# The fourth norm, the gates and the small experts of a two-layer transformer kernel, from three stages to one in token rows

## The chip, the core and the metric

The kernel runs on one core of one Trainium2 chip. The metric is the time of one execution on the device in microseconds, the median of several runs. Engines are named as in the profile: PE is TensorE's matmul, PEld its weight load, DVE is VectorE, ACT is ScalarE, POOL is GpSimd, SP is SyncE, whose queue (SPq) issues DMAs.

## The reference, cut to what matters

4096 tokens of 256 values pass attention, a mixture of 64 experts, a scan layer (called mamba here) and a mixture of 8 small experts. Only the end of it is touched, where x is the sum so far:

```
m = mean(x); v = var(x); xn = (x - m) / sqrt(v + 1e-5)      # the fourth norm
logits = xn @ gate_w                                         # [token, 8]
topv, topi = top_k(logits, 2);  w = softmax(topv)
u = xn @ Wu[e];  v = xn @ Wv[e]                              # 8 experts of 64 columns
s = silu(u) * v;  Y = s @ Wo[e]
x = x + sum over the two chosen experts of w * Y
```

All products are f32. All 8 experts are computed for all tokens; the gates of those not chosen are zero.

## The kernel before

A program of stages. Each stage has its own tiles and semaphores and ends in a barrier over all engines (`Stage.__exit__`). T is 4096, P 128, D 256 (KD = 2 parts of 128), CH 512 tokens a chunk, NCH 8 chunks, TT 32 tiles of 128 tokens, E2 8 experts of R2 = 64 columns, so 512 hidden columns (KR = 4 parts of 128). The sum x lives in SBUF as `x_t`, columns of x on the partitions and tokens along the row.

The last instruction of the mamba stage is a DVE add into `x_t` (L1976). Behind it come three stages:

- **ln4** (`layernorm`, L66 to L182; the same function serves the first norm and does not change). PE takes the mean of each chunk with a matrix of 1/256 (L136), DVE subtracts it into `xn` (L163), ACT squares (L178), PE sums the squares to rows (L143), ACT takes the root (L182), DVE the reciprocal (L167), PE spreads it over the partitions (L151), DVE multiplies (L171).
- **sgate** (`small_gates`). PE makes the logits with a tile of tokens as the weights and `w_gate`'s 8 columns streaming (L2026), 64 products. Then DVE ranks, ACT takes the exponential, DVE normalises, PE turns the gates to rows (L2034) and ACT copies them to `gate_rows` (L2043).
- **small** (`small_layer`). For each chunk and each of the 4 parts m of the hidden columns PE multiplies u and v (L2127, 512 tokens streaming) and spreads the gates (L2129), ACT takes silu (L2145), DVE multiplies twice (L2158, L2161); then PE makes the output (L2135), DVE adds it to `x_t` (L2166) and SP stores the chunk (L2111), 512 KB. The loops are hardware loops (`Fori`).

An f32 product is two matmul instructions on PE in the trace, each with its weight load, so "x4" stands for two products (k = 0, 1); a transpose is one.

Other places that the prediction names: in the experts stage PE turns two blocks (L1285), makes six products of 128 streaming columns (L1297) and two of 256 (L1306, L1307). In the attention's tail PE turns four blocks (L1086) and makes eight products of 64 columns with a tile of tokens as the weights (L1097); DVE runs `bn_stats` (L789) and the choice of the top 8 of 64 logits (`max`, L803, `match_replace`, L806, the comparison, L808). Attention and mamba load the table that holds both logarithm and exponential by hand at their start (L956, L1788).

## Time and profile before

| | |
|---|---|
| median of 3 runs | 4662.27 us (4660.63 to 4669.66) |
| the profiled execution's own time | 4662.15 us |
| its span, first to last instruction | 4660.4 us |
| mean granted TensorE clock | 0.923 |
| PE busy | 3890.5 us, 83% |
| DVE busy | 3056.5 us, 66% |
| ACT busy | 2308.8 us, 50% |
| the last instruction of mamba ends at | 4346.15 us |
| the three stages that change, with the end of the span | 314.25 us |

Busy shares are means over all stages, most of which are not touched. Times in the rows are from the span's start. A granted clock of 1.00 is 2.4 GHz, 0.50 is 1.2 GHz. A busy time of PE counts the fill of its pipeline with each group, so the spacing of starts is what a product costs in a stream.

### The profile page before, as it was taken

How to read it: one execution, taken by the hardware profiler on the slowest of the kernel's cores; microseconds unless marked ns; L12 is line 12 of the kernel's file. 1: busy time of each engine (PE TensorE's matmuls, PEld its weight loads, DVE VectorE, ACT ScalarE, POOL GpSimd, SP SyncE). 2: the span in 40 equal slices, each digit the busy share in tenths (PEclk: the TensorE clock that was granted, in tenths of full speed). 3: DMA queues.
4: the chain of work that ended last, by engine and by line, in shares of the span. 5: the costliest groups of instructions: out<-in, count | busy, mean ns of one | idle time of the engine just before them, and what ended most of it. 6: DMA issues, size and time to landing. Idle time of an engine off the chain costs nothing. (4 is left out here: it accounts for less than half of the span.)

```text
span 4660.4 us, 61407 instructions
## 1 busy us (share of the span) xinstructions
PE 3890.5 (83%) x19743; PEld 1920.3 (41%) x19750; DVE 3056.5 (66%) x3772; ACT 2308.8 (50%) x4695; POOL 2292.8 (49%) x2655
## 2 busy tenths in 40 slices
PE   8799999999999999539999997555677777776789
PEld 2333333333333333239888886222223323332333
DVE  5578778878888788334333332555599999999322
ACT  4477777777777777414333332222344444443111
POOL 2445454353223122067777776642577777776000
PEclk8899999999999999869999998677789999998799
DMA  5533222231211212149999997331111111111000
GB/s 191 166 95 86 60 76 76 53 79 42 76 44 46 74 48 49 34 141 339 328 324 328 324 320 225 144 115 56 63 41 43 39 39 43 43 41 41 6 27 23
DMA packets 237726, 511.31 MB, mean 110 GB/s; under 512 B 48649, under 2 KB 114079, under 8 KB 231188
## 3 DMA queue, kind: packets, MB, share of 16 engines
q1 hardware_dynamic: 193764, 397.79, 27.5%
q0 software_dynamic: 43664, 109.80, 7.4%
q8 instruction: 156, 2.56, 0.2%
q14 instruction: 142, 1.16, 0.1%
HBM read 411.20 MB, written 104.60 MB: 111 GB/s over the span
## 5 line engine op out<-in xcount | busy, mean ns | idle before, releaser
L764 DVE TENSOR_REDUCE attn_part_max<-attn_score_q 128x2 f32<-128x1024 f32 (+1 forms) x1152 | 1298.1, 1162 | 304.8 <-PE attn_score_q L1007 202.5
L906 ACT ACTIVATE attn_prob<-attn_score 128x512 f32<-128x512 f32 (+3 forms) x2304 | 1158.6, 566 | 392.4 <-PE attn_score L1045 388.1
L1045 PE MATMUL attn_score<-attn_q_rows,attn_k_rows 99*128 99x512 bf16 (+3 forms) x2304 | 745.3, 365 | 4.1 <-ACT attn_prob L906 4.1
L1908 POOL TENSOR_TENSOR mb_gain<-mb_dtx,mb_b_row 128x2048 f32<-128x2048 f32 x128 | 579.2, 4525 | 272.9 <-DVE mb_h L1954 245.9
L1954 DVE TENSOR_TENSOR_SCAN mb_h<-mb_decay,mb_last,mb_gain 128x512 f32<-128x512 f32 x512 | 617.7, 1265 | 73.1 <-POOL mb_gain L1908 27.9
L1063 PE MATMUL attn_acc<-attn_prob,attn_v_all 128*32 128x512 f32 (+3 forms) x4608 | 624.2, 569 | 6.7 <-DVE attn_part_max L764 4.1
L1838 ACT ACTIVATE mb_decay<-mb_dt,mb_a_col 128x512 f32<-128x512 f32 x512 | 350.0, 686 | 416.0 <-DVE mb_h L1954 413.2
L1007 PE MATMUL attn_score_q<-attn_k_rows,attn_q_rows 96*128 96x512 bf16 x1792 | 534.7, 379 | 10.7 <-DVE attn_v_all L755 6.2
L1766 PE MATMUL mb_ps_y<-mb_ch,mb_ident 128*128 128x512 f32 x1024 | 539.1, 677 | 1.9 <-DVE mb_ch L1962 1.9
L1297 PE MATMUL exp_ps_h<-exp_x_k,exp_w_gu 128*128 128x128 f32 x3840 | 483.1, 276 | 3.1 <-DMA exp_w_dn<-in_down 3.1
L1045 PEld LDWEIGHTS attn_score<-attn_q_rows,attn_k_rows 99*128 99x128 bf16 x2304 | 216.2, 96 | 649.7 <-ACT attn_prob L906 415.5
L1297 PEld LDWEIGHTS exp_ps_h<-exp_x_k,exp_w_gu 128*128 128x128 f32 x3840 | 455.2, 193 | 4.7 <-DMA exp_w_dn<-in_down 4.6
L1261 DVE TENSOR_TENSOR exp_h_a<-exp_act_a,exp_ps_h 128x128 f32<-128x128 f32 x320 | 92.2, 288 | 456.3 <-ACT exp_act_b L1233 453.5
L659 POOL TENSOR_SCALAR_AFFINE_SELECT attn_prob<-attn_prob 128x128 f32<-128x128 f32 x512 | 131.2, 292 | 500.7 <-ACT attn_prob L906 500.4
L1208 POOL DMA_INDIRECT y_rows<-exp_y,exp_to_row x320 | 325.2, 1016 | 102.8 <-issue 71.7
L1202 POOL DMA_INDIRECT exp_rows<-x_rows,exp_from_row x320 | 309.3, 967 | 105.4 <-issue 83.0
L1766 PEld LDWEIGHTS mb_ps_y<-mb_ch,mb_ident 128*128 128x128 f32 x1024 | 224.8, 220 | 250.8 <-issue 244.0
L1962 DVE TENSOR_TENSOR mb_ch<-mb_h,mb_ps_c 128x2048 f32<-128x2048 f32 x128 | 292.8, 2288 | 11.8 <-DVE mb_h L1954 0.5
L1758 PE MATMUL mb_ps_c<-mb_c_part,mb_sel 96*128 96x512 bf16 x128 | 53.1, 415 | 283.0 <-DVE mb_ch L1962 280.4
L730 POOL DMA_INDIRECT slot_meta<-attn_meta,attn_slot x256 | 250.8, 980 | 67.7 <-issue 55.5
L1232 ACT ACTIVATE exp_act_a<-exp_ps_h 128x128 f32<-128x128 f32 x320 | 88.7, 277 | 391.5 <-PE exp_ps_h L1297 389.9
L1007 PEld LDWEIGHTS attn_score_q<-attn_k_rows,attn_q_rows 96*128 96x128 bf16 x1792 | 172.9, 98 | 164.0 <-DVE attn_part_max L764 12.1
(258 smaller groups left out, 5045.9 us busy)
## 6 DMA issues: line engine op xcount, KB each, us to landing
exp_w_gu<-in_gate_up SPq DMA_DIRECT2D x320, 512.0 KB
csin_got<-y_rows POOLq DMA_DIRECT2D x32, 1024.0 KB
mb_b_row<-b_rows SPq DMA_DIRECT2D x128, 256.0 KB
exp_w_dn<-in_down SPq DMA_DIRECT2D x320, 64.0 KB
num_rows<-attn_acc_sb SPq DMA_DIRECT2D x128, 128.0 KB
attn_half<-num_rows SPq DMA_DIRECT2D x32, 512.0 KB, 5.6
qk_rows<-qkv_part SPq DMA_DIRECT2D x32, 384.0 KB
attn_q_rows<-qk_rows SPq DMA_DIRECT2D x128, 96.0 KB
```

The source lines that it names most:

```text
L764: dve.tensor_reduce(part_max[:, p % PART_RING, 2 * a:2 * a + 2, q:q + 1], score_q[:, item % 2, :, 0:width], AX_X, ALU.max).then_inc(max_ta ...
L906: act.activation(prob[:, s % 2, r, lo:CH], score[:, item % 3, lo:CH], ACT.Exp, scale=DH ** -0.5).then_inc(score_taken, 1)
L1007: mm = pe.matmul(out, lhs, k_rows[0:ROWS, k0:k0 + CH], start=True, stop=True)
L1045: pe.matmul(score[:, item % 3, lo:CH], k_rows[0:ROWS + 3, k0:k0 + P], q_rows[0:ROWS + 3, p % Q_RING, lo:CH], start=True, stop=True).then_i ...
L1063: mm = pe.matmul(acc[32 * r:32 * r + 32, lo:CH], v_all[:, 4 * q + r, c:c + 32], prob[:, s % 2, r, lo:CH], start=(q == 0 and j > 0), stop=( ...
L1202: pool.indirect_dma_start(out=rows[:, t % RING, :], out_offset=None, in_=xn_dram, in_offset=bass.IndirectOffsetOnAxis(from_row[:, t:t + 1], 0)
L1208: pool.indirect_dma_start(out=yt_dram, out_offset=bass.IndirectOffsetOnAxis(to_row[:, t:t + 1], 0), in_=y[:, t % RING, :], in_offset=None, ...
L1297: mm = pe.matmul(ps_h[:, u, m * P:(m + 1) * P], w_gu[:, v, at:at + P], x_k[:, u, k, :], start=(k == 0), stop=(k == KD - 1))
L1766: mm = pe.matmul(ps_y[:, m, :], ident[:], ch[:, g % 2, m, :], start=(n == 0), stop=(n == NS - 1))
L1838: act.activation(decay[:, i % 2, :], dt[:, c % 2, m, :], ACT.Exp, scale=a_col[:, m, n:n + 1]).then_inc(decay_ready, 1)
L1908: pool.tensor_tensor(gain[:, g % 2], dtx[:, c % 2], b_row[:, g % RING, :].unsqueeze(1).to_broadcast([P, KI, CH]), ALU.mult).then_inc(gain_ ...
L1954: dve.tensor_tensor_scan(h[:, m, :], decay[:, i % 2, :], gain[:, g % 2, m, :], last[:, n, m:m + 1], ALU.mult, ALU.add).then_inc(h_ready, 1)
```

## The change

One stage does the work of three. `x_t` itself, not a normed copy, is the weight operand of all products of the first layer. The mean goes out of the weights: `column_mean` makes the mean of each column of a weight matrix, `center` subtracts it, so that x times the centred matrix is (x - mean) times the old one. The factor 1 / std comes in later as a scale per token: in the silu, in the exponentials, and in the gates (for v). Products come out with tokens on the partitions: each tile of 128 tokens streams all 512 hidden columns (`product_u`, `product_v`). `turn` transposes x to rows for the statistics (`bn_stats`, `bn_aggr`) and for the sum, `turn_made` transposes the gated product back, `product_o` gives output rows, and the output is stored by rows, 1 KB each. The program of the stage is written out, without hardware loops. The host's transposition of the output falls away.

```
-def small_gates(nc, w, xn, gate_rows):
...
-def small_layer(nc, w, xn, gate_rows, x_t, out):
...
+def small_experts(nc, w, x_t, out):
+    TPC = CH // P
+    ROWS = 3
+    HALF = TPC // 2
...
+        rows = s.sb("rows", [P, ROWS, TPC, D])
+        silu = s.sb("silu", [P, 2, KR * P])
+        gated = s.sb("gated", [P, 2, KR * P])
+        made = s.sb("made", [P, 2, KR * P])
+        hid = s.sb("hid", [P, 2, KR, P])
+        ps_u = s.ps("ps_u", [P, 2, KR * P])
+        ps_v = s.ps("ps_v", [P, KR * P])
+        ps_h = s.ps("ps_h", [P, KR * P])
+        ps_o = s.ps("ps_o", [P, 2, D])
+        ps_t = s.ps("ps_t", [P, HALF, D])
+        ps_l = s.ps("ps_l", [P, CH])
...
+        def stores(c):
+            return [(0, TPC)] if c < NCH - 1 else [(0, HALF), (HALF, HALF + 1), (HALF + 1, TPC)]
...
+                sp.dma_start(ident[:], w["ident"]).then_inc(ident_in, 16)
+                sp.dma_start(w_gate[:], w["gate1"]).then_inc(gate_in, 16)
+                sp.dma_start(w_u[:], w["w_u"]).then_inc(u_in, 16)
+                sp.dma_start(w_v[:], w["w_v"]).then_inc(v_in, 16)
+                sp.dma_start(w_o[:], w["w_o2"]).then_inc(o_in, 16)
+                for c in range(NCH):
+                    for a, b in stores(c):
+                        sp.wait_ge(added, c * TPC + b)
+                        sp.dma_start(out[c * CH + a * P:c * CH + b * P, :].rearrange("(i p) d -> p i d", p=P),
+                                     rows[:, c % ROWS, a:b, :]).then_inc(out_stored[c % ROWS], 16)
+                for v in range(ROWS):
+                    sp.wait_ge(out_stored[v], 16 * sum(len(stores(c)) for c in range(v, NCH, ROWS)))
...
+                def column_mean(ps, wt):
+                    for k in range(KD):
+                        mm = pe.matmul(ps, ones[:], wt[:, k, :], start=(k == 0), stop=(k == KD - 1))
+                    return mm
+                def turn(c, n):
+                    j = 2 * c + n
+                    if j >= 1:
+                        pe.wait_ge(rows_copied, j)
+                    for a in range(HALF):
+                        i = c * TPC + n * HALF + a
+                        for k in range(KD):
+                            mm = pe.transpose(ps_t[:, a, k * P:(k + 1) * P], x_t[:, k, i * P:(i + 1) * P], ident[:])
+                    mm.then_inc(turned, 1)
+                def logit(c):
+                    pe.wait_ge(gate_centered, 1)
+                    if c >= 1:
+                        pe.wait_ge(logits_copied, c)
+                    for a in range(TPC):
+                        i = c * TPC + a
+                        for k in range(KD):
+                            mm = pe.matmul(ps_l[:, a * E2:(a + 1) * E2], x_t[:, k, i * P:(i + 1) * P], w_gate[:, k, :],
+                                           start=(k == 0), stop=(k == KD - 1))
+                    mm.then_inc(logits_ready, 1)
+                def product_u(i):
+                    pe.wait_ge(u_centered, 1)
+                    if i >= 2:
+                        pe.wait_ge(silu_ready, i - 1)
+                    for k in range(KD):
+                        mm = pe.matmul(ps_u[:, i % 2, :], x_t[:, k, i * P:(i + 1) * P], w_u[:, k, :], start=(k == 0),
+                                       stop=(k == KD - 1))
+                    mm.then_inc(u_ready, 1)
+                def product_v(i):
+                    pe.wait_ge(v_centered, 1)
+                    if i >= 1:
+                        pe.wait_ge(made_ready, i)
+                    for k in range(KD):
+                        mm = pe.matmul(ps_v[:], x_t[:, k, i * P:(i + 1) * P], w_v[:, k, :], start=(k == 0), stop=(k == KD - 1))
+                    mm.then_inc(v_ready, 1)
+                def turn_made(i):
+                    pe.wait_ge(made_ready, i + 1)
+                    if i >= 1:
+                        pe.wait_ge(hid_ready, i)
+                    for k in range(KR):
+                        mm = pe.transpose(ps_h[:, k * P:(k + 1) * P], made[:, i % 2, k * P:(k + 1) * P], ident[:])
+                    mm.then_inc(hid_turned, 1)
+                def product_o(i):
+                    pe.wait_ge(hid_ready, i + 1)
+                    if i >= 1:
+                        pe.wait_ge(added, i)
+                    for k in range(KR):
+                        mm = pe.matmul(ps_o[:, i % 2, :], hid[:, i % 2, k, :], w_o[:, k, :], start=(k == 0), stop=(k == KR - 1))
+                    mm.then_inc(o_ready, 1)
+                pe.wait_ge(ident_in, 16)
+                turn(0, 0)
+                pe.wait_ge(const_ready, 2)
+                pe.wait_ge(gate_in, 16)
+                column_mean(ps_l[:, 0:E2], w_gate).then_inc(gate_mean, 1)
+                turn(0, 1)
+                pe.wait_ge(u_in, 16)
+                column_mean(ps_u[:, 0, :], w_u).then_inc(u_mean, 1)
+                logit(0)
+                pe.wait_ge(v_in, 16)
+                column_mean(ps_v[:], w_v).then_inc(v_mean, 1)
+                pe.wait_ge(o_in, 16)
                 for i in range(TT):
+                    c, a = divmod(i, TPC)
+                    product_u(i)
+                    if c + 1 < NCH and a < 2:
+                        turn(c + 1, a)
+                    if i >= 1:
+                        turn_made(i - 1)
+                    product_v(i)
+                    if c + 1 < NCH and a == 1:
+                        logit(c + 1)
+                    if i >= 1:
+                        product_o(i - 1)
+                turn_made(TT - 1)
+                product_o(TT - 1)
...
+                def copy_rows(c, n):
+                    act.wait_ge(turned, 2 * c + n + 1)
+                    if c >= ROWS:
+                        act.wait_ge(out_stored[c % ROWS], 16 * (c // ROWS))
+                    act.activation(rows[:, c % ROWS, n * HALF:(n + 1) * HALF, :], ps_t[:], ACT.Copy).then_inc(rows_copied, 1)
+                def copy_logits(c):
+                    act.wait_ge(logits_ready, c + 1)
+                    if c >= 1:
+                        act.wait_ge(less_ready, c)
+                    act.activation(logits[:], ps_l[:, 0:TPC * E2].rearrange("p (i e) -> p i e", i=TPC), ACT.Copy
+                                   ).then_inc(logits_copied, 1)
+                def inverse_std(c):
+                    act.wait_ge(moments_ready, TPC * (c + 1))
+                    act.activation(log_var[:], moments[:, :, 1], ACT.Ln, bias=eps[:]).then_inc(log_ready, 1)
+                    act.wait_ge(log_ready, c + 1)
+                    if c >= 2:
+                        act.wait_ge(gates_ready, c - 1)
+                    act.activation(rstd[:, c % 2, :], log_var[:], ACT.Exp, scale=-0.5).then_inc(rstd_ready, 1)
+                def exponentials(c):
+                    act.wait_ge(less_ready, c + 1)
+                    act.wait_ge(rstd_ready, c + 1)
+                    for a in range(TPC):
+                        ins = act.activation(ex[:, a, :], less[:, a, :], ACT.Exp, scale=rstd[:, c % 2, a:a + 1])
+                    ins.then_inc(ex_ready, 1)
+                def silu_u(i):
+                    c, a = divmod(i, TPC)
+                    act.wait_ge(u_ready, i + 1)
+                    act.wait_ge(rstd_ready, c + 1)
+                    if i >= 2:
+                        act.wait_ge(gated_ready, i - 1)
+                    act.activation(silu[:, i % 2, :], ps_u[:, i % 2, :], ACT.Silu, scale=rstd[:, c % 2, a:a + 1]).then_inc(silu_ready, 1)
+                def copy_hid(i):
+                    act.wait_ge(hid_turned, i + 1)
+                    if i >= 2:
+                        act.wait_ge(o_ready, i - 1)
+                    act.activation(hid[:, i % 2], ps_h[:].rearrange("p (k t) -> p k t", k=KR), ACT.Copy).then_inc(hid_ready, 1)
+                act.wait_ge(const_ready, 2)
+                copy_rows(0, 0)
+                copy_rows(0, 1)
+                copy_logits(0)
+                inverse_std(0)
+                exponentials(0)
+                for i in range(TT):
+                    c, a = divmod(i, TPC)
+                    silu_u(i)
+                    if c + 1 < NCH and a < 2:
+                        copy_rows(c + 1, a)
+                    if i >= 1:
+                        copy_hid(i - 1)
+                    if c + 1 < NCH and a == 1:
+                        copy_logits(c + 1)
+                    if c + 1 < NCH and a == 2:
+                        inverse_std(c + 1)
+                        exponentials(c + 1)
+                copy_hid(TT - 1)
...
+                def center(wt, ps, mean_ready):
+                    dve.wait_ge(mean_ready, 1)
+                    width = wt.shape[2]
+                    return dve.tensor_tensor(wt[:], wt[:], ps.unsqueeze(1).to_broadcast([P, KD, width]), ALU.subtract)
+                def row_stats(c, n):
+                    dve.wait_ge(rows_copied, 2 * c + n + 1)
+                    for a in range(n * HALF, (n + 1) * HALF):
+                        dve.bn_stats(stats[:, a, :], rows[:, c % ROWS, a, :]).then_inc(stats_ready, 1)
+                def row_moments(c):
+                    if c >= 1:
+                        dve.wait_ge(log_ready, c)
+                    for a in range(TPC):
+                        dve.wait_ge(stats_ready, c * TPC + a + 1)
+                        dve.bn_aggr(moments[:, a, :], stats[:, a, :]).then_inc(moments_ready, 1)
+                def choose(c):
+                    at = 9 * c
+                    dve.wait_ge(logits_copied, c + 1)
+                    if c >= 1:
+                        dve.wait_ge(ex_ready, c)
+                        dve.wait_ge(gate_step, 4 * c)
+                    for a in range(TPC):
+                        dve.max(top[:, a, :], logits[:, a, :]).then_inc(top_step, 1)
+                    dve.wait_ge(top_step, at + TPC)
+                    dve.memset(top[:, :, 2:], 3.0e38).then_inc(top_step, 1)
+                    dve.wait_ge(top_step, at + TPC + 1)
+                    for a in range(TPC):
+                        dve.match_replace(less[:, a, :], top[:, a, :], logits[:, a, :], -3.0e38).then_inc(top_step, 1)
+                    dve.wait_ge(top_step, at + 9)
+                    dve.tensor_tensor(chosen[:], logits[:], less[:], ALU.not_equal).then_inc(gate_step, 1)
+                    dve.wait_ge(gate_step, 4 * c + 1)
+                    dve.tensor_tensor(less[:], logits[:], top[:, :, 0:1].to_broadcast([P, TPC, E2]), ALU.subtract).then_inc(less_ready, 1)
+                def gate_weights(c):
+                    dve.wait_ge(ex_ready, c + 1)
+                    if c >= 2:
+                        dve.wait_ge(gated_ready, (c - 1) * TPC)
+                    dve.tensor_tensor(chosen[:], chosen[:], ex[:], ALU.mult).then_inc(gate_step, 1)
+                    dve.wait_ge(gate_step, 4 * c + 2)
+                    dve.tensor_reduce(ex_sum[:, 0, :], chosen[:], AX_X, ALU.add).then_inc(gate_step, 1)
+                    dve.wait_ge(gate_step, 4 * c + 3)
+                    dve.reciprocal(ex_sum[:, 1, :], ex_sum[:, 0, :]).then_inc(gate_step, 1)
+                    dve.wait_ge(gate_step, 4 * c + 4)
+                    dve.tensor_tensor(ex_sum[:, 2, :], ex_sum[:, 1, :], rstd[:, c % 2, :], ALU.mult).then_inc(scale_ready, 1)
+                    dve.wait_ge(scale_ready, c + 1)
+                    dve.tensor_tensor(gates[:, c % 2], chosen[:], ex_sum[:, 2, :].unsqueeze(2).to_broadcast([P, TPC, E2]),
+                                      ALU.mult).then_inc(gates_ready, 1)
+                def weigh(i):
+                    c, a = divmod(i, TPC)
+                    dve.wait_ge(silu_ready, i + 1)
+                    dve.wait_ge(gates_ready, c + 1)
+                    dve.tensor_tensor(gated[:, i % 2, :].rearrange("p (e r) -> p e r", e=E2),
+                                      silu[:, i % 2, :].rearrange("p (e r) -> p e r", e=E2),
+                                      gates[:, c % 2, a, :].unsqueeze(2).to_broadcast([P, E2, R2]), ALU.mult).then_inc(gated_ready, 1)
+                def times_v(i):
+                    dve.wait_ge(v_ready, i + 1)
+                    dve.wait_ge(gated_ready, i + 1)
+                    if i >= 2:
+                        dve.wait_ge(hid_turned, i - 1)
+                    dve.tensor_tensor(made[:, i % 2, :], gated[:, i % 2, :], ps_v[:], ALU.mult).then_inc(made_ready, 1)
+                def add(i):
+                    c, a = divmod(i, TPC)
+                    row = rows[:, c % ROWS, a, :]
+                    dve.wait_ge(o_ready, i + 1)
+                    dve.tensor_tensor(row, row, ps_o[:, i % 2, :], ALU.add).then_inc(added, 1)
+                center(w_gate, ps_l[:, 0:E2], gate_mean).then_inc(gate_centered, 1)
+                row_stats(0, 0)
+                center(w_u, ps_u[:, 0, :], u_mean).then_inc(u_centered, 1)
+                row_stats(0, 1)
+                row_moments(0)
+                choose(0)
+                center(w_v, ps_v[:], v_mean).then_inc(v_centered, 1)
+                gate_weights(0)
+                for i in range(TT):
+                    c, a = divmod(i, TPC)
+                    weigh(i)
+                    times_v(i)
+                    if i >= 1:
+                        add(i - 1)
+                    if c + 1 < NCH:
+                        if a < 2:
+                            row_stats(c + 1, a)
+                        if a == 1:
+                            row_moments(c + 1)
+                            choose(c + 1)
+                        if a == 3:
+                            gate_weights(c + 1)
+                add(TT - 1)
...
-        with nc.sbuf_tensor("xn4", [P, KD, T], F32) as xn:
-            layernorm(nc, "ln4", w, x_t, xn)
-            small_experts(nc, w, xn, x_t, out)
+        small_experts(nc, w, x_t, out)
...
-    out = nc.dram_tensor("out_x", (P, KD, T), F32, kind="ExternalOutput").ap()
+    out = nc.dram_tensor("out_x", (T, D), F32, kind="ExternalOutput").ap()
```

## Rows read from the trace of the kernel before

**Rows 1.** Windows: length, busy us (instructions), PEclk, DMA share, GB/s.

```profile
4346.20:4393.20 47.00, 40.53 (x80) 11.97 (x80) 26.50 (x26) 11.09 (x11) 0.24 (x2) 0.86 0.00 1
4393.20:4442.00 48.80, 33.25 (x160) 30.05 (x160) 10.98 (x39) 6.37 (x10) 0.00 (x0) 0.54 0.01 2
4442.00:4448.60 6.60, 0.00 (x0) 0.00 (x0) 0.00 (x0) 1.28 (x1) 0.00 (x0) 0.71 0.65 241
4448.60:4660.40 211.80, 206.48 (x448) 80.35 (x448) 54.29 (x80) 28.09 (x39) 0.00 (x0) 0.99 0.05 20
```

**Rows 2.** The chain that ended last, its last pieces: start, length, what.

```profile
4643.35 1.92 PE small_ps_u L2127 x4
4645.27 1.72 PE small_ps_v L2127 x4
4646.98 1.05 PE small_ps_g L2129 x2
4648.03 7.08 PE small_ps_o L2135 x16
```

**Rows 3.** Windows of PE alone: length, busy, granted clock, DMA share, GB/s.

```profile
4395.50:4423.00 27.50, 27.45 (x128) 0.50 0.00 1
4455.00:4650.00 195.00, 195.00 (x427) 1.00 0.05 19
```

**Rows 4.** Timeline where mamba ends: start, length, engine, line, instruction.

```profile
4345.46 0.69 DVE L1976 TENSOR_TENSOR x_t<-x_t,mb_misc 128x512 f32<-128x512 f32 x1 [3.79 <-PE mb_misc L1748]
4347.02 0.33 SPq L120 DMA_DIRECT2D ln_to_row<-in_to_row  x1
```

**Rows 5.** Timeline of PE in the experts stage, one step.

```profile
2802.60 0.40 PE L1285 MATMUL exp_ps_x<-exp_ident,exp_rows 128*128 128x128 f32 x2
2802.84 1.50 PE L1297 MATMUL exp_ps_h<-exp_x_k,exp_w_gu 128*128 128x128 f32 x12
2804.18 0.60 PE L1306 MATMUL exp_ps_y<-exp_w_gu,exp_h_a 128*128 128x256 f32 x2
2804.61 0.59 PE L1307 MATMUL exp_ps_y<-exp_w_dn,exp_h_b 128*128 128x256 f32 x2
```

**Rows 6.** Timelines of the attention's tail: transposes, the group behind them, logits.

```profile
660.90 0.66 PE L1086 MATMUL attn_score<-attn_ident,x_t 128*128 128x128 f32 x4
661.49 1.07 PE L1063 MATMUL attn_acc<-attn_prob,attn_v_all 128*32 128x512 f32 x8
...
353.50 2.00 PE L1097 MATMUL attn_score<-attn_w_gate,attn_half 128*128 128x64 f32 x16
```

**Rows 7.** Timelines at the starts of sgate and small.

```profile
4393.64 0.42 SPq L2019 DMA_DIRECT2D sgate_ident<-in_ident  x1
...
4395.48 6.78 PE L2026 MATMUL sgate_ps<-sgate_w_gate,xn 128*128 128x8 f32 x31 [4.22 <-DMA sgate_ident<-in_ident]
...
4448.62 3.45 PE L2127 MATMUL small_ps_u<-xn,small_w_u 128*128 x4 [7.82 <-DMA small_spread<-in_spread]
```

**Rows 8.** Groups by line and form: count, busy us, mean ns.

```profile
L1811 ACT ACTIVATE mb_mag<-mb_misc,mb_bias 128x512 f32<-128x512 f32 x28 | 19.2, 687 | 70.2 <-PE mb_misc L1731 70.2
L2158 DVE TENSOR_TENSOR small_prod<-small_silu,small_ps_v 128x512 f32<-128x512 f32 x32 | 22.0, 688 | 125.3 <-ACT small_silu L2145 125.3
L789 DVE BATCH_NORM_STATS2 attn_stats<-attn_half 128x6 f32<-128x256 f32 x32 | 11.2, 413 | 1.9 <-ACT attn_half L924 1.9
```

**Rows 9.** Timeline of DVE, first and last of the attention's choice of 8.

```profile
359.58 0.60 DVE L803 MAX8 attn_top<-attn_logits 128x8 f32<-128x64 f32 x4
...
360.98 0.42 DVE L808 TENSOR_TENSOR attn_chosen<-attn_logits,attn_replaced 128x256 bf16<-128x256 f32 x1
```

**Rows 10.** Timeline of ACT around one table load in small.

```profile
4622.48 0.60 ACT L2145 ACTIVATE small_silu<-small_ps_u 128x512 f32<-128x512 f32 x1 [4.09 <-PE small_ps_g L2129]
4623.09 1.28 ACT L2145 ACT_TABLE_LOAD   x1
```

**Rows 11.** Timeline of DVE, the last add.

```profile
4655.24 1.28 DVE L2166 TENSOR_TENSOR x_t<-x_t,small_ps_o 128x512 f32 x2 [5.13 <-PE small_ps_o L2135]
```

213 lines of the change are left out of this document (58 added, 155 removed).

## The prediction

> **What bounds the kernel now.** I read the windows of the three stages first. From mamba's last add to the end of the span are 314.2 us: 47.0 in ln4, 48.8 in sgate, 6.6 in which small waits for its weights, 211.8 in small [rows 1]. See that PE is busy 206.5 of the last 211.8 us, but only 73.8 of the 95.8 before. So small is bound by PE, and the two stages ahead of it by hand-overs and by the clock.
>
> Then the chain that ended last: in small it is PE alone. One part m of a chunk is u 1.92, v 1.72, g 1.05, four times, then the output 7.08 [rows 2]: 4 x 4.69 + 7.08 = 25.8 us a chunk, where 0.2 of every u and of every g is a weight load that did not hide. The clock: 1.00 in small, but 0.50 for the 27.5 us in which PE makes the logits, although it is busy throughout [rows 3]. At 0.50 the same four instructions of 512 columns take 3.45 us [rows 7] against 1.72.
>
> **What goes.** All of ln4 and sgate, both barriers behind them, and in small the 64 instructions of g with their unhidden loads (32 x 1.05, and 0.2 at each u: some 40 us). Mamba and all before it stay.
>
> **What comes: PE's work.** By tile of 128 tokens, at the full clock:
>
> - `product_u`, `product_v`: each two products of 512 streaming columns, four instructions, 1.72 us as v's in a stream [rows 2]. 32 x 3.44 = 110.1. The weights are now tiles of x, but of the same 128x128.
> - `product_o`: four products of 256 columns. In the experts' stage two instructions of 256 columns take 0.43 (2804.18 to 2804.61) [rows 5], so eight take 1.74. 31 in the loop, 53.9.
> - `turn_made`: four transposes. In attention four take 0.59 until the next group starts (660.90 to 661.49) [rows 6]; in the experts' stage two take 0.24 [rows 5], which would make it 0.48. I take 0.59, since here too other groups stand around each. 31 x 0.59 = 18.3.
> - `turn`: the same four transposes, 14 in the loop, 8.3.
> - `logit`: 16 instructions of 8 columns per chunk. The nearest at full clock are 16 of 64 columns with a tile of tokens as weights, 2.0 us [rows 6]; sgate's at 0.50 took 27.5 / 128 = 0.215 each [rows 3], half of which is 0.107 and would give 1.72. I take 1.9. Seven in the loop, 13.3.
>
> Sum of the loop: 203.9 us. That is 6.4 a tile, 25.5 a chunk, as much as small's 25.8: the transposes and logits cost what g and its loads did. The gain is ln4 and sgate, less a longer start.
>
> **What lies beside it.** DVE per chunk: weigh and times_v at 0.69 each, four times [rows 8]; adds and `bn_stats` at 0.41 (256 elements), four each [rows 8]; the choice at most 1.8 plus two small operations (359.58 to 361.40 for 64 logits a tile, here 8) [rows 9], 2.1; `bn_aggr` and the gates, nine short ones, I estimate at 1.8 from the 0.15 spacing of the four `max`. Sum 12.7 of 25.5. ACT: silu 0.69 with a scale per token (L1811, the nearest with an operand per partition [rows 8]), copies 0.60, table loads at 1.28 [rows 10]; some 12 of 25.5. Both are half idle, so it is a question of order.
>
> In a tile, from the start of `product_u(i)`: u ends at 1.7, silu runs 2.0 to 2.7 (0.3 us for each hand-over from PE), the copy of the hidden block is done at 3.3, and `product_o(i-1)` wants it at 1.72 + 0.59 + 1.72 = 4.0. `turn_made(i-1)` wants made(i-1), which was ready 0.9 us before the tile began. Each has slack. The narrow place is a = 3. In the tile before it ACT stops for `inverse_std` and `exponentials`. In time from the start of tile a = 2, DVE has added and done the statistics at 2.2 and the choice at 4.3. The stage sets no table, so I count a load for Ln, one for Exp, one back to Silu: ACT is through with the exponentials near 7.4 and has Silu's table at 8.7. u of tile a = 3 is there at 6.04 + 1.72 = 7.5; silu is done at 9.4, and the copy that `product_o` wants near 9.8 is done at about 10.2 to 10.8. A stall of 0.4 to 1.0, say 0.7, seven times: 5 us. With one load fewer, or the last load run ahead of its wait, it is nothing.
>
> Behind the waiting copy nothing else is queued that PE wants before the next u; behind `choose`, which blocks DVE until the logits are copied, stand the weigh and times_v of tile a = 2, done at 5.9, wanted at 7.8. The stores go by SP, whose queue has nothing else; a chunk's rows are reused two chunks later, some 25 us after their store is issued.
>
> *A rule beside this row.* The Trainium skill (ScalarE: Activation LUTs, What ACT_TABLE_LOAD costs) says that a switch of tables costs 1.28 us and a drain of 1.38 more. The trace agrees on the load, 1283 ns, and shows no drain ahead of it: the load starts 0.01 us behind the silu [rows 10]. With the drain, two or three switches would push the copy 2.8 to 4.1 us further, and the end by 20 to 29 us.
>
> **The start.** Mamba's add ends at 4346.15; SP issued the first DMA of the next stage at 4347.02 [rows 4]. `ident` is now the first; in sgate PE started 1.84 behind its issue [rows 7], so at 4348.9. PE has stood for 3.5 us by then (small's first four instructions, 7.8 us behind the last work, took 3.45 [rows 7]), and I take the low clock: `turn(0,0)` 1.2, the copy and its hand-over 0.9, `turn(0,1)` 1.2 give 4352.1. The means of u at 3.45 [rows 7] give 4355.6, 16 logits at 0.215 4359.0, the means of v 1.7 to 3.4, 4361. The three weight tiles have landed by then (in small, 6.2 us after the first issue [rows 7]). `center` of v stands on DVE behind the choice of chunk 0 and is done near 4364, when `product_v(0)` wants to start: 1 us for that and for first products at the low clock. The loop so starts at 4362 in effect. With the full clock all along, 4357.
>
> **The end.** Behind the loop `turn_made` 0.59, hand-over and copy 0.9, `product_o` 1.74, hand-over and add 0.7. Before, the last add ended at 4656.5 and the span at 4660.4, 3.9 later [rows 11], with 512 KB to store; now it is 128 KB, I take 2.9. Together 6.9.
>
> **Sum.** 4362 + 203.9 + 5 + 6.9 = 4577.8 as the end of the span, 82.6 less than 4660.4. The profiled execution's own time was 1.75 us over its span and at 4662.15 it is the median of the runs (4662.27): 4579.5.
>
> **The rivals.**
>
> - *ACT or the clock takes some of it back.* The copy at a = 3 comes later than I count, because ACT's queue is in order and the table loads stand in it: 7 times 2 to 4 us in place of 0.7, the time 4589 to 4603. Or the logits bring the clock down as in sgate: they are 1.9 us of short products in the middle of long ones, and if 4 to 7 us of each chunk then run at 0.50, it loses 2 to 3.5, 14 to 25 in all, 4593 to 4604. For it: rows 3. Against it: mamba's PE work is interrupted as well, and small at a busy 195 of 195 us never fell. Chance together 0.23. *Beside it:* the Trainium skill (TensorE: Matmul & The Clock Gate, A second HAM failure mode) tells of a kernel whose short PE idles between groups made the clock swing; this is that mechanism, and no row of before shows it in this stage.
> - *Less is saved than any of this, but something:* several waits a tile of which I see none, 1 to 2 us each, 4604 to 4645. Chance 0.06.
> - *Slower: the tile becomes a ring.* PE's queue is in order and `ps_v` and `ps_h` are single, so if made(i) were not ready a tile ahead, PE would stand for the whole round trip: u 1.72, v 1.72, hand-over 0.3, times_v 0.69, transposes 0.59, hand-over and copy 0.9, output 1.74 = 7.7 a tile, with turns and logits 267, and the statistics, choice, loads and gates of a chunk in the open, some 9 us seven times: 330 instead of 209, and the time 4701. It decides once the loop takes over 291 us, 9.1 a tile. Against it: the order puts product_o and the next u between v(i) and `turn_made(i)`, 3.5 us for the 1.0 that is needed. Chance 0.02.
> - *Better:* the start at the full clock, no stall, transposes at 0.48: 4357 + 199 + 6.9 + 1.75 = 4565. This is the lower end of the likeliest case.
> - *No change within the 0.2% (9 us) that a measurement of this kernel can tell* needs 83 us to be lost and no more: 0.01.
>
> **The numbers.** Likeliest, chance 0.68: PE-bound, 4564 to 4589, with 4579.5. The range goes to the top of the second case, 4603. Faster by over 0.2%: 0.97; within: 0.01; slower: 0.02.
>
> **What would show it.** Right: one stretch from 4346 to about 4578, PE's first transposes at 4349, the first long `small_ps_u` of the loop near 4362; then 6.4 us a tile with four `small_ps_u` instructions 1.72 apart; DVE's wait for PE long in total, PE's for DVE near zero; a wait of PE for ACT's copy of `small_hid` in every fourth tile only; three table loads a chunk, each 1.28. Wrong: a granted clock under 1.00 in the windows of the loop; PE idle ahead of `turn_made` (a ring); `small_ps_o` above 1.74 for eight; transposes above 0.59 for four, each 0.1 us of which is worth 4.5 us in the loop; logits above 1.9.

## The result: 102.8 us less, 20 us more than forecast

| | before | changed kernel |
|---|---|---|
| median of the runs | 4662.1 us (4660.63 to 4669.66, 4 runs) | 4559.33 us (4558.79 to 4563.58, 4 runs) |
| profiled execution, its span | 4660.4 | 4561.9, own time 4563.58 |
| mamba's last add ends | 4346.15 | 4344.16 |
| from there to the end of the span | 314.2 | 217.7 |

The ratio is 0.9778 (95% interval 0.9763 to 0.9794). The forecast was 4579.5, the range 4564 to 4603: the direction was right, and the time lies 4.7 us under the range.

Below, the *stage's width* is the last line of this table, read from a kernel's own profiled execution. I judge edits by it: they leave what is ahead of it as it was (e7 and e8 apart, which move one matrix out of mamba's own storage), yet mamba's end alone fell anywhere from 4342.1 to 4352.3 in the 14 executions profiled for this study, so whole times can't tell 3 us. The stage itself repeats closely: in the changed kernel and the five edits that share its start (e1, e2, e3, e4, e6) `product_u(0)` begins 12.92 to 12.99 us behind mamba's end, and from `product_u(0)` to the last `turn_made` e1, e2 and e9 each take 195.63 us.

**Windows of the changed kernel:** the start, the loop, its middle, the end. Columns: window, length, then busy us (instructions) of PE, PEld, DVE, ACT, POOL, the granted clock, the DMA share, GB/s.

```profile
4344.20:4357.10 12.90, 9.98 (x36) 6.46 (x37) 4.20 (x24) 1.89 (x5) 0.24 (x2) 0.74 0.37 129
4357.10:4553.00 195.90, 195.26 (x788) 124.33 (x787) 84.15 (x297) 84.00 (x152) 0.00 (x0) 1.00 0.06 21
4375.00:4550.00 175.00, 174.36 (x705) 111.47 (x704) 73.13 (x258) 73.46 (x134) 0.00 (x0) 1.00 0.07 22
4553.00:4562.00 9.00, 4.88 (x22) 3.46 (x20) 1.55 (x4) 0.60 (x1) 0.00 (x0) 1.00 0.09 29
```

One stretch stands where four stood [rows 1]. PE is busy 195.3 of 195.9 us at 1.00, DVE and ACT 84 each. The ring and the clock that swings are both absent.

**Timeline of the start:** start, length, engine, line, instruction, and in brackets the idle time ahead and what ended it.

```profile
4343.47 0.69 DVE L1976 TENSOR_TENSOR x_t<-x_t,mb_misc 128x512 f32<-128x512 f32 x1 [3.79 <-PE mb_misc L1748]
...
4346.76 0.74 PE L2108 MATMUL small_ps_t<-small_ident,x_t 128*128 128x128 f32 x4 [3.33 <-DMA small_ident<-in_ident]
...
4349.73 3.78 PE L2098 MATMUL small_ps_u<-small_w_u,small_ones 128*128 128x512 f32 x4 [0.35 <-DMA small_w_u<-in_w_u]
4353.30 2.19 PE L2118 MATMUL small_ps_l<-small_w_gate,x_t 128*128 128x8 f32 x16
...
4355.35 1.96 PE L2098 MATMUL small_ps_v<-small_w_v,small_ones 128*128 128x512 f32 x4
...
4357.15 1.88 PE L2127 MATMUL small_ps_u<-small_w_u,x_t 128*128 128x512 f32 x4
```

Read durations from start to start: a group's printed length takes in the tail of its last instruction. The means of u take 3.57 us, the same four instructions for v 1.80. Windows of the same start show where the granted clock changed:

```profile
4346.70:4347.00 0.30, 0.24 (x2) 0.24 (x3) 0.00 (x0) 0.00 (x0) 0.00 (x0) 1.00 1.10 73
4347.30:4353.90 6.60, 6.25 (x18) 3.75 (x16) 1.19 (x4) 1.19 (x2) 0.00 (x0) 0.50 0.58 232
4354.10:4357.10 3.00, 3.00 (x17) 2.10 (x17) 2.80 (x21) 0.70 (x3) 0.00 (x0) 1.00 0.03 5
```

PE stood 3.3 us and came back at the full clock; it lost it within the first transposes (0.57 us for the four) and had it again from 4354.1, inside the logits. `product_u(0)` begins 13.0 us behind mamba's end; I had 15.85.

**Timeline of PE in one tile, a = 1:**

```profile
4361.02 1.88 PE L2127 MATMUL small_ps_u<-small_w_u,x_t 128*128 128x512 f32 x4
4362.74 0.60 PE L2108 MATMUL small_ps_t<-small_ident,x_t 128*128 128x128 f32 x4
4363.18 0.60 PE L2144 MATMUL small_ps_h<-small_ident,small_made 128*128 128x128 f32 x4
4363.61 1.88 PE L2136 MATMUL small_ps_v<-small_w_v,x_t 128*128 128x512 f32 x4
```

u takes 1.72 as priced. Four transposes take 0.44 and 0.43, where I had 0.59. The 16 logits that follow take 1.70 (4365.33 to 4367.04), where I had 1.9.

**Timeline of tile a = 3, ACT and PE:**

```profile
4376.05 1.28 ACT L2218 ACT_TABLE_LOAD   x1
...
4376.60 1.88 PE L2136 MATMUL small_ps_v<-small_w_v,x_t 128*128 128x512 f32 x4
...
4377.35 0.69 ACT L2218 ACTIVATE small_silu<-small_ps_u,small_rstd 128x512 f32<-128x512 f32 x1
4377.93 0.59 ACT L2224 ACTIVATE small_hid<-small_ps_h 128x512 f32<-128x512 f32 x1
...
4378.57 1.99 PE L2152 MATMUL small_ps_o<-small_w_o,small_hid 128*128 128x256 f32 x8
```

v ends at 4376.60 + 1.72 = 4378.32 and `product_o` begins at 4378.57: a stall of 0.25, plus 0.1 of a weight load that usually hides. It is the same in all seven chunks that prepare a next one (v takes 1.97 or 1.98 there and 1.72 elsewhere). The silu stood behind its table load, though u, its input, had ended at 4376.32, 1.0 us before the load did.

**Groups and a wait of the changed kernel.** Groups: count, busy us, mean ns, idle ahead. The wait: us in total, times, longest.

```profile
L2144 PE MATMUL small_ps_h<-small_ident,small_made 128*128 128x128 f32 x128 | 19.2, 273 | 0.0
L2199 ACT ACT_TABLE_LOAD x7 | 9.0, 1283 | 0.1
L2203 ACT ACT_TABLE_LOAD x7 | 9.0, 1283 | 0.1
L2218 ACT ACT_TABLE_LOAD x8 | 10.3, 1283 | 0.1
```

```profile
PEld small_ps_o L2152 <- ACT small_hid L2224: 8.8, 14, 0.9
```

Three loads a chunk, no idle time ahead of `turn_made`, and one late operand: `small_hid`. It delays the weight load ahead of `product_o`, and most of the 8.8 us lies under v's products.

### The profile page after: what moved, and what is told of

Its sections match the earlier page's. It is cut to its first block and busy times, and to the rows that moved or that the text cites. A ratio compares the mean times of both kernels' runs of the same rounds, so it can differ in the third digit from the quotient of the medians.

```text
span 4561.9 us, 61932 instructions
## 1 busy us (share of the span) xinstructions
PE 3818.7 (84%) x19906; PEld 1932.4 (42%) x19906; DVE 3055.4 (67%) x3950; ACT 2348.3 (51%) x4792; POOL 2292.5 (50%) x2655
```

## The experiments

Each ran on one chip with the kernel before, whose median there was 4662 to 4668. "Ratio" is to that kernel, with its 95% interval; a "width" comes from one profiled execution.

| run | median us (range) | ratio | width |
|---|---|---|---|
| changed kernel | 4559.33 (4558.79 to 4563.58) | 0.9778 (0.9763 to 0.9794) | 217.7 |
| b1_no_ln4 | 4621.34 (4615.94 to 4624.87) | 0.9906 (0.9889 to 0.9922) | 269.4 |
| b2_no_gates | 4622.02 (4618.1 to 4624.0) | 0.9910 (0.9893 to 0.9926) | 271.9 |
| b3_small_alone | 4569.54 (4567.08 to 4570.26) | 0.9796 (0.9779 to 0.9812) | 220.8 |
| e1_one_set | 4561.68 (4560.67 to 4563.9) | 0.9784 (0.9767 to 0.9800) | 215.2 |
| e2_copy_first | 4561.53 (4558.79 to 4568.89) | 0.9787 (0.9770 to 0.9803) | 215.2 |
| e3_copy_twice | 4571.65 (4569.17 to 4575.53) | 0.9804 (0.9788 to 0.9821) | 225.0 |
| e4_three_turns_less | 4559.88 (4555.95 to 4562.61) | 0.9780 (0.9764 to 0.9796) | 212.1 |
| e6_turns_and_set | 4556.29 (4553.19 to 4559.4, 2 runs) | 0.9767 (0.9747 to 0.9786) | 205.0 |
| e5_logits_first | 4575.65 (4574.05 to 4578.05) | 0.9812 (0.9795 to 0.9828) | 229.3 |
| e7_ident_kept | 4570.93 (4567.04 to 4575.8) | 0.9800 (0.9783 to 0.9816) | 220.8 |
| e8_both | 4567.79 (4562.99 to 4577.61) | 0.9795 (0.9776 to 0.9814) | 218.2 |
| e9_warm_start | 4557.79 (4556.46 to 4567.07) | 0.9767 (0.9748 to 0.9785) | 213.1 |

b1 to b3, e4 and e6 leave work out; they are there to price it.

### Where the 96.5 us of the stages came from: b1, b2, b3

Theory: all of it is the two stages that went, and the new loop costs as much as small's. Rival: what was won there is partly something of the merged stage. All three edit the kernel before. b1 feeds x itself to the gates and to small:

```diff
-            layernorm(nc, "ln4", w, x_t, xn)
-            small_experts(nc, w, xn, x_t, out)
+            small_experts(nc, w, x_t, x_t, out)
```

> The kernel before with the ln4 stage left out; sgate and small read x itself, so nothing is normed. Theory (the gain of the change is that the two stages ahead of small go, each with its whole width in time, since nothing runs beside them): 47 us less, and the logits behind it may start at the full clock for some microseconds, 1 to 3 more: 4611 to 4616. Rival (part of ln4's width is waiting that another stage would take over, weights or barriers): 35 us less or under.

b2 leaves out logits, choice and gates, and fills `gate_rows` with a constant in a stage of its own:

```diff
-        small_gates(nc, w, xn, gate_rows)
+        with Stage(nc, "sgate") as s:
+            with s.block() as block:
+                @block.gpsimd
+                def _(pool):
+                    pool.memset(gate_rows[:], 0.125)
```

> The kernel before with the sgate stage left out; in its place a stage of one fill on POOL sets all gates to 1/8. Theory: 48.8 us less the width of the fill's stage, which I put at 5 to 10 us: 40 to 44 us less, 4618 to 4622, and small as wide as before, 211.8. Rival (the granted clock: small's first products run at the low clock for longer, since PE idles ahead of them): small over 214.

b3 does both; the constant is filled inside small, beside its weights' transfers.

> The kernel before with both ln4 and sgate left out; small reads x itself and gates of 1/8 that POOL fills while the weights load. Theory (the change costs about as much as small alone did: all that norm and gates cost in the new stage was paid by the work of g and its unhidden loads that went): stage width 0.9 to the entry, 6.6 for the weights, 211.8 to 213.3: 219 to 221 us from mamba's end to the end, against 217.7 of the changed kernel; 4564 to 4570. Rival (the new stage is faster than small for another reason, its hidden waits): small alone under 215 or over 224.

The widths are smaller than before's 314.2 by 44.9, 42.4 and 93.4. b2's width and b3's lie where they were expected. b1 is a miss by 2 us: 44.9 and not 47, and its median of 4621.34 lies above the expected 4611 to 4616. The 1 to 3 us that the logits were to gain from a full clock at their start did not come: without ln4 ahead of them they kept the low clock, 27.5 us for 128 instructions as in [rows 3]. PE's timeline of b1:

```profile
4355.65 27.47 PE L2026 MATMUL sgate_ps<-sgate_w_gate,x_t 128*128 128x8 f32 x128 [4.05 <-DMA sgate_ident<-in_ident]
```

There is a second, smaller effect of the clock at the start of small. From the first product of u to the end of the span b2 takes 213.3 us and b3 213.2, against 211.8 in the kernel before, which b2 was expected to keep. In these two the first four instructions of u take 3.57 us and the four of v behind them 2.99 and 2.87, against 1.72 at the full clock; in the kernel before u takes 3.28 and the clock is back when v starts (1.00 from 4452.00).

What follows: the old small without norm and gates is 220.8 us wide, and the new stage, which does norm, logits, choice and gates too, 217.7. From the first product of u to the end of the span b3 takes 213.2 us (4352.19 to 4565.4) and the changed kernel 204.8: g's products and their loads, some 40 us, are replaced by 45 groups of transposes and the logits, 31.5 us. The start takes 5.4 of these 8.4 us back (`product_u(0)` 13.0 us behind mamba's end, against 7.6). So 93 of the 96.5 us are the two stages, as the theory has it, and 3 are the merged stage's own, as the rival has it.

### The loop: is it PE alone? e3, e4, e1, e2, e6

Theory: PE sets the pace, and ACT costs it a few tenths in every fourth tile, where `small_hid` stands behind a table load. Rival: ACT has the slack I gave it, and what is missing on PE is weight loads. e3 doubles the copy:

```diff
+                    act.activation(extra[:], ps_h[:], ACT.Copy)
                     act.activation(hid[:, i % 2], ...
```

> The changed kernel with a second copy of each hidden block on ACT, ahead of the one that product_o waits for: 32 x 0.5 us = 16 us more ACT work, nothing else. Theory (ACT has some 0.7 us of slack in three tiles of four and none in the fourth, behind the table loads): the extra copy is hidden in tiles 0 to 2 of a chunk and comes through in tile 3, once for the exponentials that start later and once for itself: 7 x 1.0 + 0.5 at the end = 7 to 8 us slower. Rival A (ACT sets the pace of every tile): 16 us slower. Rival B (ACT is off the path altogether): 0.5 us slower, at the end alone.

It came out 7.3 us wider, as the theory has it: v at a = 3 takes 2.95 us where it took 1.97, 0.98 more in each of seven chunks. e4 has `turn_made` do one of its four transposes behind the first tile, so that 93 are left out:

```diff
-                    for k in range(KR):
+                    for k in range(KR if i == 0 else 1):
                         mm = pe.transpose(ps_h
```

> The changed kernel, but turn_made turns one of its four blocks (all four only for the first tile), so the output layer gets stale hidden values for the other three; everything else is as it was. It leaves out 31 x 3 transposes. Theory (the loop is bound by PE and a transpose in this stream costs 0.109 us, 0.44 for four, as the changed kernel's trace shows): 10.1 us less PE work; in every fourth tile product_o already waits for ACT's copy, which does not come earlier, so some 2 us of it come back: 7.5 to 10 us faster in the stage. Rival A (a transpose costs 0.15, as I took from the attention's tail): 13.6 us less. Rival B (the transposes lie in waits of PE for the other engines): under 2 us.

A miss: 5.6 us, and neither rival's number. The transposes did go, at 0.11 each (a group of one now runs from 4380.48 to 4380.59), which is 10 us; but PE waits at every a = 3, as its timeline and its wait show:

```profile
4376.50 0.70 PE L2152 MATMUL small_ps_o<-small_w_o,small_hid 128*128 128x256 f32 x2 [0.74 <-ACT small_hid L2224]
```

```profile
PE small_ps_o L2152 <- ACT small_hid L2224: 5.9, 8, 0.7
```

Seven of these eight waits, 5.2 us, are in the loop. From the end of u of tile a = 2 ACT has silu, copy, logarithm, exponentials, silu and copy to do, with three table loads among them, about 8.0 us; PE meanwhile had 0.43 + 1.72 + 1.72 + 1.72 + 0.43 + 1.72, 7.75, of which e4 takes two times 0.33. So over these two tiles of four the engines were level, ACT the longer by 0.25 us, and 7 x 0.66, 4.6 of the 10 us, went into its wait. e1 takes one table load out, by loading ahead of the logarithm the set that also holds the exponential:

```diff
+                    act.preload_act_table_set("natural_log_exp_and_others")
                     act.wait_ge(moments_ready, TPC * (c + 1))
```

> The changed kernel with the table that holds logarithm and exponential loaded by hand ahead of Ln, so that Exp behind it needs no load: 7 loads of 1.28 us fewer. Theory (the only wait of the loop is at the fourth tile of each chunk, 0.25 us of waiting and 0.1 of a weight load that is not hidden, because ACT is late behind three loads): the wait goes, 1.5 to 2.5 us less in the stage. Rival A (a switch costs 1.28 and a further drain of about 1.4 that the rows do not show, so ACT is later than it seems and the wait is from that): no load fewer helps by more, 3 us and above. Rival B (the 0.25 is the semaphore's way and not ACT's lateness): no change.

e2 keeps the loads and changes ACT's order where it matters:

```diff
+                    if a == 3:
+                        copy_hid(i - 1)
                     silu_u(i)
...
-                    if i >= 1:
+                    if i >= 1 and a != 3:
                         copy_hid(i - 1)
```

> The changed kernel with one order changed on ACT: in the fourth tile of a chunk the copy of the hidden block goes ahead of the silu. No work is added or left out. Theory (what product_o waits for there is the silu with its table load, which stands ahead of the copy in ACT's queue): the copy is done some 1.2 us earlier, product_o does not wait, 1.5 to 2.5 us less in the stage, and the later silu is hidden, since weigh and times_v of that tile have over 3 us of slack. Rival (the silu is as urgent as the copy): the stall moves to turn_made of the next tile and the time stays.

Both gave a width of 215.2, 2.5 us less, at the top of what was expected: it is the same stall. (e1 takes out seven loads in the loop but adds one ahead of it, for chunk 0: 16 in the stage in place of 22.) With the stall gone, `product_o` at a = 3 takes 1.72, and in e2 the delay of its weight load shrank from 8.8 us to 2.4:

```profile
PEld small_ps_o L2152 <- ACT small_hid L2224: 2.4, 7, 0.9
```

What is left over PE's own spacing in the loop is 0.09 us at each `product_o` that follows the logits (1.81 in place of 1.72). So the rival of unhidden weight loads is worth 0.6 us and ACT's lateness 2.5.

e6 puts e4 and e1 together, to see whether e4's missing part was this wait.

> The changed kernel with three of four blocks of turn_made left out and with the one table for Ln and Exp loaded by hand, the two edits of e4_three_turns_less and e1_one_set together. Alone they took 5.6 and 2.5 us off the stage's 217.7 us. Theory (a transpose is worth its 0.109 us each, 10.1 in all and 0.3 at the end, but behind it ACT's chain of table loads comes up as the bound of every fourth tile and gave 4 us back): with one load fewer that chain is no bound, so together they take 12.5 to 13, a stage of 204.8 to 205.5 us, more than the sum of the two. Rival (the other 4 us of the transposes lie in waits that have nothing to do with the tables): the two add up, 8.1 less, a stage of 209.6.

12.7 us less than the changed kernel, where the two alone gave 5.6 and 2.5, as forecast. So the transposes are all there once ACT is off the path: 10.1 + 2.5 = 12.6, 0.109 us for each of the 93.

### The logits and the clock: e5

Theory: 16 short products among long ones leave the clock alone, 128 in a row bring it down. Rival: the low clock in sgate [rows 3] came from its idle time before. e5 makes all logits ahead of the loop:

```diff
-                logit(0)
+                all_logits()
...
-                    if c + 1 < NCH and a == 1:
-                        logit(c + 1)
```

> The changed kernel with the logits of all 32 tiles (128 instructions of 8 columns) in one block ahead of the loop in place of 16 there and 16 in each of seven chunks. The same work. Theory (many short products in a row bring the granted clock down, as in sgate, where 128 took 27.5 us at 0.50, while 16 among long products do not): the block takes 22 to 27 us, the first long products behind it run at 0.50 too, and the loop is 12 us shorter: 11 to 17 us slower in all. Rival (the clock goes by whether PE is busy): the block takes 13.7 at the full clock and the total does not change.

11.5 us wider, at the low end of the theory's 11 to 17. The block of 128 in PE's timeline, its window, and two parts of it:

```profile
4353.74 24.21 PE L2115 MATMUL small_ps_l<-small_w_gate,x_t 128*128 128x8 f32 x128
```

```profile
4353.50:4378.00 24.50, 24.50 (x130) 24.26 (x129) 2.16 (x7) 0.02 (x1) 0.00 (x0) 0.57 0.00 1
4354.20:4357.50 3.30, 3.30 (x30) 3.30 (x31) 1.95 (x7) 0.00 (x0) 0.00 (x0) 0.98 0.00 0
4357.60:4377.80 20.20, 20.20 (x98) 20.20 (x97) 0.00 (x0) 0.00 (x0) 0.00 (x0) 0.50 0.00 1
```

24.2 us where 8 groups of 16 take 13.6 at 1.70, with PE busy all of the 24.5 us and no idle time inside. The clock was up for 30 of them (0.98 from 4354.2 to 4357.5) and fell to the low level at 4357.6, while PE did nothing but products of 8 columns and did not stand at all. The rival falls: no idle time is needed for the fall. The means of v and the first product of u behind the block ran at 0.50 too, as expected.

### The start: e7, e8, e9

e7 hands on mamba's identity matrix, so that the first transfer and the first wait of the stage go:

```diff
-                sp.dma_start(ident[:], w["ident"]).then_inc(ident_in, 16)
...
-                pe.wait_ge(ident_in, 16)
                 turn(0, 0)
```

> The changed kernel with the identity matrix kept in SBUF from the mamba stage on, so that the new stage's first DMA is w_gate and its first transposes wait for no load. Theory (PE stands 3.3 us at the entry of the stage, the granted clock falls, and the column means of u run at 0.50, 3.57 us; with a stand of 1.9 us, as at the entry of ln4 in the kernel before, it stays at 1.00): the first transposes 1.7 us earlier, w_u lands 0.47 earlier and its means take 1.7 to 1.8: 2.3 to 2.8 us less in the stage. Rival (the clock falls all the same, or w_u's landing is the bound of the start): 0.5 us.

A miss by some 5.5 us: 3.1 wider, where theory and rival both had it narrower. e8 is e7 with e2's order of ACT.

> The changed kernel with both the kept identity matrix and ACT's copy ahead of the silu in every fourth tile. Theory: the two lie in different places (the start, the loop), so they add: 217.7 - 2.5 - 2.5 = 212.7 us of stage, some 5 us (0.1%) under the changed kernel, which the times themselves can hardly tell. Rival (the start's gain is hidden by the chain of chunk 0's gates): 215.

A miss by the same amount at the start, with e2's 2.6 us kept. PE's timeline of e7:

```profile
4348.10 0.63 PE L2104 MATMUL small_ps_t<-kept_ident,x_t 128*128 128x128 f32 x4 [1.65 <-PEq L66]
4349.70 0.58 PE L2094 MATMUL small_ps_l<-small_w_gate,small_ones 128*128 128x8 f32 x4 [0.98 <-DMA small_w_gate<-in_gate]
...
4352.32 3.78 PE L2094 MATMUL small_ps_u<-small_w_u,small_ones 128*128 128x512 f32 x4 [1.10 <-DMA small_w_u<-in_w_u]
4355.89 3.42 PE L2114 MATMUL small_ps_l<-small_w_gate,x_t 128*128 128x8 f32 x16
4359.17 3.76 PE L2094 MATMUL small_ps_v<-small_w_v,small_ones 128*128 128x512 f32 x4
4362.72 1.58 PE L2123 MATMUL small_ps_u<-small_w_u,x_t 128*128 128x512 f32 x2
```

```profile
4348.00:4350.00 2.00, 0.92 (x7) 0.75 (x7) 0.00 (x0) 0.60 (x1) 0.24 (x2) 1.00 0.41 37
4350.30:4363.40 13.10, 12.00 (x29) 7.12 (x29) 4.90 (x26) 3.31 (x9) 0.00 (x0) 0.50 0.28 112
```

The transposes begin 0.9 us behind mamba's end (4347.18), 1.7 us sooner than in the changed kernel, and PE then stands for the weights instead: 1.65, 0.98 and 1.10 us, 3.7 in all, as long as the 3.33 and 0.35 of the changed kernel. The means of u begin 5.1 us behind mamba's end, 0.4 sooner. But the clock, full for the first transposes here too, is at 0.50 from 4350.3 to 4363.4, 13 us where the changed kernel had 6.6. So logits and means of v take 3.3 and 3.6 us where they took 2.05 and 1.80, `product_u(0)` begins at 15.5 instead of 13.0 (15.4 in e8), and 0.6 us more are lost on the loop's first products. The work is the same, only the clock differs. Why it came back later here these two runs don't say, and it stays open. e9 tests the clock by itself: it is e2 with three products of 512 columns that nobody reads, put where PE would stand.

```diff
+                def warm(n):
+                    for _ in range(n):
+                        pe.matmul(ps_v[:], x_t[:, 0, 0:P], x_t[:, 0, 0:KR * P], start=True, stop=True)
...
+                warm(2)
                 pe.wait_ge(ident_in, 16)
...
+                warm(1)
                 pe.wait_ge(u_in, 16)
```

> The changed kernel with the copy of the hidden block ahead of the silu in every fourth tile, and with three products of 512 columns on PE whose result nobody reads: two ahead of the wait for ident, one ahead of the wait for w_u. So PE has 1.7 us of work in the 3.3 us in which it stood, and 0.9 more before the means of u. Theory A (the start is long because the clock is low in it): means of u in 1.7 to 1.8 us and not 3.6, the 16 logits in 1.7, and product_u(0) 10.7 to 11.2 us behind mamba's last add in place of 13.0; the stage 212.9 to 213.4 wide, against 215.2 for the same kernel without the three products. Theory B (the start is bound by the transfers and by DVE's centring, and its clock is no matter, or the clock falls though PE is fed): product_u(0) at 13.0 or later and the stage 215.2 or more. Only the stage's width can tell, 2 us being 0.05% of the whole.

PE's timeline and its window:

```profile
4353.18 1.95 PE L2098 MATMUL small_ps_v<-x_t 128*128 128x512 f32 x4 [1.65 <-PEq L66]
4354.98 0.60 PE L2112 MATMUL small_ps_t<-small_ident,x_t 128*128 128x128 f32 x4
...
4357.82 1.98 PE L2102 MATMUL small_ps_u<-small_w_u,small_ones 128*128 128x512 f32 x4
4359.64 1.85 PE L2122 MATMUL small_ps_l<-small_w_gate,x_t 128*128 128x8 f32 x16
4361.34 1.96 PE L2102 MATMUL small_ps_v<-small_w_v,small_ones 128*128 128x512 f32 x4
4363.14 1.88 PE L2131 MATMUL small_ps_u<-small_w_u,x_t 128*128 128x512 f32 x4
```

```profile
4353.10:4363.10 10.00, 9.73 (x42) 5.76 (x43) 4.02 (x23) 1.89 (x5) 0.24 (x2) 1.00 0.48 166
```

The granted clock is 1.00 throughout, the means of u begin 5.56 us behind mamba's end as in the changed kernel (5.57) and take 1.82, and `product_u(0)` begins 10.9 us behind mamba's end (4352.26). The width is 213.1, 2.1 under e2 and 4.6 under the changed kernel: as theory A has it. So the low clock after mamba cost 2.1 us of the start, and useless work took it back. By whole times e9 is not shown to beat the changed kernel (0.9767 against 0.9778, intervals that overlap); by the stage's width it is the best complete version tried.

## Why the prediction was wrong, step by step

From the forecast span 4577.8 to the measured 4561.9 are 15.9 us, and the median lies 4.25 under the profiled execution where I had taken none. I count that 4.25 and the 2.0 of mamba's end as spread of what isn't touched: mamba's end alone ranges over 10 us between executions. The 15.9:

| term | forecast | measured | difference |
|---|---|---|---|
| mamba's end | 4346.15 | 4344.16 | -2.0 |
| mamba's end to `product_u(0)` | 15.85 | 13.0 | -2.9 |
| loop (4357.15 to 4555.29) | 203.9 + 5 | 198.1 | -10.8 |
| end | 6.9 | 6.6 | -0.3 |

- **What goes: right**, by b1 to b3. That small's loop and the new one cost nearly the same was right to 1 us a chunk (24.8 against 25.8; forecast 25.5).
- **The failed step is the price of `turn_made` and `turn`:** "I take 0.59, since here too other groups stand around each". The mechanism was right; this term of the sum was too large. Measured 0.435; 45 groups, 7.0 us. The 0.59 ran from the start of four transposes to the start of attention's next group [rows 6]. In that trace the four start 0.165, 0.110 and 0.109 us apart, and the next group 0.20 behind the last of them. So about 0.06 is the entry of a group that PE had waited for, and 0.09 lies ahead of the next group's first weight load, for which the profile names no wait:

```profile
660.90 0.42 PEld L1086 LDWEIGHTS attn_score<-attn_ident,x_t 128*128 128x128 f32 x4 [0.29 <-ACT attn_prob L906]
661.48 0.16 PEld L1063 LDWEIGHTS attn_acc<-attn_prob,attn_v_all 128*32 128x32 f32 x8 [0.17 <-issue]
```

Neither is transposing, and neither came in the new loop. What the 0.09 was, no run shows. The evidence lay beside it: two transposes in 0.24 in the experts' stage [rows 5], which I mentioned and set aside. Even that, 0.48, was high: 4 x 0.109.
- **Logits 1.9: wrong by 0.2**, 1.4 us. The halved 0.107 of [rows 3] was nearly exact (1.70). **`product_o` 1.74: right** (1.72 or 1.73, and 1.81 behind the logits; 54.1 us in the loop against 53.9). **u and v 1.72: exact.**
- **The stall of 5 us: right in place and kind, too large.** Without a stall the loop takes 195.6 (e9, 4363.14 to 4558.77); the changed kernel's 198.1 is 2.5 more, 0.36 a chunk where I had 0.7. The load back to Silu does run ahead of silu's wait for u (from 4376.05, with u ending at 4376.32). I had said that the stall would then be nothing; it started only 0.27 us ahead, which was not enough.
- **The start: a low clock was in it, but 2.9 us too long in all.** I had the clock low from the first transposes to the loop. It was full when they began and again from 4354.1, so `turn(0,0)` took 0.57 and not 1.2, the logits 2.05 and not 3.4, and the 1 us for centring v was never there. The means of u, at 0.50 throughout, took 3.57; the 3.45 of [rows 7] is a printed length in which the clock rose. e7 has 15.5 us, near my 15.85, but it doesn't wait for the identity matrix and has no wait for centring either: that the two agree is in part chance.
- **The rule beside the row** (the Trainium skill, ScalarE: Activation LUTs, What ACT_TABLE_LOAD costs: a drain of 1.38 us beside each load) is not borne out: the 22 loads of the stage have 0.1 us of idle time ahead in each group of 7 or 8, and the silu behind the load of 4376.05 starts 0.02 us after it. e1 alone would not decide this, since the stall that it could take away was 2.5 us by either price.
- **The rivals.** ACT and the clock taking it back: not seen in the loop at all (granted clock 1.00, PE busy 195.3 of 195.9). One argument against it was worth nothing: mamba's PE work is interrupted, and there the clock did fall (0.55 in 4330.00 to 4340.00 of the kernel before). The prediction also called the rival of short products and that of short idles of PE one mechanism; e5's clock fell with no idle time. The ring and several waits a tile: not seen. The time came out beyond the "better" case, 4565, because that kept 0.48 for transposes, 1.9 for logits and the profiled execution's own place among the runs.
- **Slips in the arithmetic**, without weight: 4 x 0.43 is 1.72, not 1.74; the tile a = 2 is 5.77 us by the prediction's own prices, not 6.04 (the 7.5 that it goes on with fits 5.77).
- **The range** was built from one side's bounds on the big risks and none on the small terms' prices. Its low end should have had the lower reading of every nearest row (0.44 to 0.48 for transposes, 1.7 for logits) and, outside the stage, the spread of what isn't touched, some us either way. The time lies 4.7 us under the range. Either the 7.0 us of the transposes or the 6.2 us outside the stage is enough for that, so how far it missed is in part luck of the runs; that the stage itself was priced 14 us too long is not.

## What to carry to other kernels

Price a group of instructions in the middle of a stream, and not from a place where PE had waited for it or stood behind it: 0.15 us times 45 groups was more than the margin by which the range was missed. Where ACT's chain is as long as PE's in even one tile of four, work taken off PE is half lost until ACT is mended (5.6 of 10 us, then 12.7 with both). Count the stage boundaries and the groups of very short products first: here 93 of 97 us were two stages that could go.

## What the runs showed of the chip

- PE busy is not enough for the full clock: 128 products of 8 columns in a row took 24.2 us (e5, granted clock 0.57) and 27.5 us (b1, 0.50) though PE never idled in them, while 16 of them among long products took 1.70 at 1.00.
- The clock of a stage's first 10 us is worth 4.6 us here, for nearly the same instructions: `product_u(0)` at 10.9 (fed with useless products), 13.0, and 15.5 us behind mamba's end. The slowest of the three (e7) began its work soonest and stood no longer in all, 3.7 us; why its clock stayed low for 13 us and not 6.6 is open.
- A table load of ACT runs ahead of the wait of the activation that needs it, and no drain shows around it: it starts 0.01 to 0.02 us behind the operation before. In e1 it is over 0.31 us before u is there:

```profile
4374.37 1.28 ACT L2219 ACT_TABLE_LOAD   x1
4375.96 0.69 ACT L2219 ACTIVATE small_silu<-small_ps_u,small_rstd 128x512 f32<-128x512 f32 x1 [0.31 <-PE small_ps_u L2127]
```
